# Causal mask of the first score pass: fused into the DVE row maximum instead of a second TensorE product

### What does this kernel compute?

```python
dot = jnp.einsum('bihd,bjhd->bhij', q, k)
causal = jnp.triu(jnp.ones((T, T), dtype=bool), k=1)
dot = jnp.where(causal, -jnp.inf, dot)
att = jax.nn.softmax(dot, axis=-1)
out = jnp.einsum('bhij,bjhd->bihd', att, v).reshape(B, T, E)
```

### What was edited?

A diagonal block gets its first product only. DVE adds a row of 512 values, 384 zeros followed by the triangle, as far as the block is wide, and takes the maximum in the same operation, which also writes the sums as bf16 into one of two scratch tiles. Ahead of it stand a wait that the scratch tile of two blocks before is free, and a semaphore increment (`apart`, one `sem_inc` on a semaphore that nobody waits for). The other 16 blocks of a unit keep the plain reduction.

```diff
-        maskq = sb("maskq", [P, P], BF16)
+        mask_row = sb("mask_row", [P, CH])
+        shifted = [sb(f"shifted{n}", [P, CH], BF16) for n in range(2)]
...
                 dve.wait_ge(top_scores, NB * u + n + 1)
-                nc.vector.reduce_max(top[:, h, col:col + 1], ps_top[n % BANKS][:, 0:w], AX.X).then_inc(top_taken, 1)
+                if j0 + w == (i + 1) * P:
+                    dve.wait_ge(top_taken, BANKS + NB * u + n - 1)
+                    apart(dve, passed)
+                    nc.vector.tensor_tensor_reduce(shifted[n % 2][:, 0:w], ps_top[n % BANKS][:, 0:w], mask_row[:, CH - w:], 1.0, 2 * NEG,
+                                                   ALU.add, ALU.max, top[:, h, col:col + 1]).then_inc(top_taken, 1)
+                else:
+                    nc.vector.reduce_max(top[:, h, col:col + 1], ps_top[n % BANKS][:, 0:w], AX.X).then_inc(top_taken, 1)
...
                 pe.wait_ge(top_taken, NB * u + n + 1)
-                diagonal = j0 + w == (i + 1) * P
-                done = nc.tensor.matmul(ps_top[n % BANKS][:, 0:w], q6[g][:, h, i * P:(i + 1) * P], k6[g][:, h // 2, j0:j0 + w],
-                                        start=True, stop=not diagonal)
-                if diagonal:
-                    done = nc.tensor.matmul(ps_top[n % BANKS][:, w - P:w], identb[:, :], maskq[:, :], start=False, stop=True)
-                done.then_inc(top_scores, 1)
+                nc.tensor.matmul(ps_top[n % BANKS][:, 0:w], q6[g][:, h, i * P:(i + 1) * P], k6[g][:, h // 2, j0:j0 + w],
+                                 start=True, stop=True).then_inc(top_scores, 1)
```

More of the change, by code:

```diff
@@ L469, in attend @@
         xs_cleared = sem("xs_cleared")
-        FILLS = 2 + 1
+        FILLS = 3 + 1
         CLEAR = HALVES * STEPS * CT // UNITS
@@ L679, in batch @@
                             scale_o(u, u + 1, 0, CPB * u + 2)
-            for dst, col in ((identb, C_ID), (maskq, C_MQ)):
-                nc.vector.tensor_copy(dst[:, :], cst[:, col:col + P]).then_inc(consts_ready, 1)
+            nc.vector.tensor_copy(identb[:, :], cst[:, C_ID:C_ID + P]).then_inc(consts_ready, 1)
+            nc.vector.memset(mask_row[:, 0:CH - P], 0.0).then_inc(consts_ready, 1)
+            nc.vector.tensor_copy(mask_row[:, CH - P:], cst[:, C_MQ:C_MQ + P]).then_inc(consts_ready, 1)
+            dve.wait_ge(consts_ready, FILLS)
             dve.sem_inc(top_taken, BANKS)
```

### Where does the old version spend its time?

The page is one execution under the profiler, slowest core; times in us unless marked ns, Lnnn a source line. Parts: engine busy times, 40 slices in busy tenths (PEclk is TensorE's granted clock), DMA queues, the critical chain, the costliest instruction groups (busy, mean ns, idle before and its releaser), DMA issues. The chain is left out here.

```text
span 1489.6 us, 31527 instructions
## 1 busy us (share of the span) xinstructions
PE 1023.2 (69%) x7796; PEld 628.9 (42%) x7796; DVE 927.6 (62%) x2750; ACT 756.6 (51%) x1623; POOL 687.5 (46%) x748
## 2 busy tenths in 40 slices
PE   6517999799979999975644340799989988730000
PEld 3202444344434444324533240688878767620000
DVE  1759888588758888606669891344436666545444
ACT  4430777477757777763212020688878767630000
POOL 9100222122222222213237777777747777347775
PEclk9868999899989999995557575899999999975555
DMA  3583143333333343312159271799999988752221
GB/s 118 188 240 100 39 151 102 98 97 98 98 98 97 121 155 86 104 40 57 54 124 218 77 181 49 218 299 299 302 265 289 280 246 252 207 145 66 67 67 48
DMA packets 291824, 217.41 MB, mean 146 GB/s; under 512 B 63013, under 2 KB 264457, under 8 KB 291721
## 3 DMA queue, kind: packets, MB, share of 16 engines
q1 hardware_dynamic: 263432, 136.48, 33.3%
q0 software_dynamic: 28288, 79.73, 17.7%
HBM read 96.33 MB, written 119.54 MB: 145 GB/s over the span
## 5 line engine op out<-in xcount | busy, mean ns | idle before, releaser
L642 DVE TENSOR_REDUCE top<-ps_top 128x1 f32<-128x512 f32 (+3 forms) x768 | 378.4, 551 | 87.6 <-PE ps_top L711 66.1
L605 ACT ACTIVATE prob<-ps_s 128x512 f32<-128x512 f32 (+3 forms) x768 | 334.7, 494 | 165.7 <-PE ps_s L719 148.5
L708 PE MATMUL ps_top<-k,q 128*128 128x512 bf16 (+3 forms) x768 | 244.5, 339 | 40.7 <-POOL oT L551 27.8
L719 PE MATMUL ps_s<-q,k 128*128 128x512 bf16 (+3 forms) x768 | 241.1, 336 | 24.9 <-ACT prob L605 13.8
L1476 DVE TENSOR_SCALAR w_st<-w_all 128x192 f32 x640 | 139.0, 278 | 184.4 <-PE ps_d L1558 135.3
L576 POOL TENSOR_SCALAR_AFFINE_SELECT prob<-prob 128x512 f32<-128x512 f32 x128 | 81.6, 638 | 240.5 <-ACT prob L605 240.5
L1558 PE MATMUL ps_d<-w_st,hT 128*128 128x128 f32 x1280 | 189.8, 292 | 0.0
L1558 PEld LDWEIGHTS ps_d<-w_st,hT 128*128 128x128 f32 x1280 | 158.9, 195 | 28.4 <-issue 28.4
L734 PE MATMUL ps_o<-prob,v_now 128*32 128x512 f32 (+3 forms) x1536 | 163.4, 504 | 3.4 <-ACT oT L593 3.4
L1439 POOL DMA_INDIRECT first_rows<-expert_out,idx_out x128 | 128.7, 1005 | 53.6 <-issue 41.0
L1183 POOL DMA_INDIRECT expert_in<-x_tok,idx_in x128 | 126.9, 992 | 54.9 <-issue 41.5
(11 more groups left out here) (184 smaller groups left out, 1218.5 us busy)
## 6 DMA issues: line engine op xcount, KB each, us to landing
expert_in<-zeros POOLq DMA_DIRECT2D x16, 2560.0 KB, 13.8
xg<-expert_in SPq DMA_DIRECT2D x160, 256.0 KB
expert_out<-y SPq DMA_DIRECT2D x160, 256.0 KB
o_tok<-L_ffn_w_down SPq DMA_DIRECT2D x32, 320.0 KB
q<-q_split SPq DMA_DIRECT2D x32, 224.0 KB
k<-k_split SPq DMA_DIRECT2D x32, 224.0 KB
o_tok<-L_ffn_w_gate SPq DMA_DIRECT2D x16, 320.0 KB
expert_in<-x_tok,idx_in POOLq DMA_INDIRECT x256
```

Of the source, the lines that this page charges most:

```text
L605: act.activation(prob[:, k % PROBS, 0:n], ps_s[k % BANKS][:, 0:n], ACT.Exp).then_inc(prob_ready, 1)
L642: nc.vector.reduce_max(top[:, h, col:col + 1], ps_top[n % BANKS][:, 0:w], AX.X).then_inc(top_taken, 1)
L708: done = nc.tensor.matmul(ps_top[n % BANKS][:, 0:w], q6[g][:, h, i * P:(i + 1) * P], k6[g][:, h // 2, j0:j0 + w], start=True, stop=not dia ...
L719: nc.tensor.matmul(ps_s[k % BANKS][:, 0:n], k6[g][:, h // 2, j * P:(j + 1) * P], q6[g][:, h, (c + 1) * CH - n:(c + 1) * CH], start=True, s ...
```

### What were the times without the change?

| | before |
|---|---|
| time, median of 3 runs | 1483.3 us (1480.45 to 1493.09) |
| span of the profiled execution, its own time | 1489.6 us |
| PE busy over the span | 1023.2 us (69%) |
| DVE busy over the span | 927.6 us (62%) |
| ACT busy over the span | 756.6 us (51%) |
| mask products (L711), 512 | 112.7 us |
| first-pass reductions (L642), 768 | 378.4 us |

### What did the forecast say?

The prediction took DVE to set the pace in some stretches of attention and PE in the others. About +48 us of DVE work less 10 us from PE gave some +37 us, about 1520 us, range 1478 to 1556.

### Faster or slower?

The kernel now needs 0.97% more time.

The kernel became slower: 1498.53 us against 1485.81 us, both the median of 7 runs, a ratio of 1.0097 (95% interval 1.0076 to 1.0118), or about 14 us by the ratio. One run of the kernel after, 1854.02 us at a granted clock of 0.546 where the others had 0.829 to 0.838, is left out of the ratio. The forecast was 1520 us, so the direction was right and the size was not.

The account below looks back on a forecast made before the run.

Parts of the forecast that it names:

- the direction: Whole kernel: predicted slower, some +37 us; chances 0.68 slower by over 1%, 0.2 within 1%, 0.12 faster by over 1%.
- share the pace by stretches: In attention, TensorE and DVE both close to full; DVE sets the pace in some stretches, PE (TensorE) in the others.
- The cost of the fused operation: 32 reductions per unit: DVE work +4.5 us, idle time absorbs perhaps 1.5, net +3 us, about +48 us over 16 units.
- this sum of durations: Per diagonal block on DVE: 382 ns operation plus 78 ns accumulator read against about 318 for a reduction, some 140 ns more.
- What the products were worth: Mask products removed from TensorE: 1.9 us per unit, 30 us over 16 units, of which a third, 10 us, counts.
- 48 - 10: Whole kernel: about +48 us from DVE's fused operations less 10 us from removed mask products, some +37 us.
- The strongest way to the other side: On DVE: no separate read, streaming like the reduction, only PE's saving left, 1470 us; faster by over 1% had chance 0.12.

### Why the direction was right and the size wrong

**The main cause.** The kernel after is slower, by a ratio of 1.0097, because the fused operation writes a scratch tile, the scratch tile needs a second wait ahead of the operation, and in the loop that wait's count must be computed by a register operation of DVE's sequencer, 32 times a unit. With a scratch region for each block, and so without that wait, the kernel with the fused operation took 1484.99 us, 0.9996 of the time before. With the wait (and the increment behind it) put into the old kernel alone it took 1503.16 us, 1.0122. With a region for each block and a constant count in the wait, which needs no register operation, it took 1485.04 us, 1.0024 of the runs of before beside it. The wait was nearly always passed already (in 371 of 384 cases the instruction behind the register operation starts 117 to 119 ns after it); it cost the time of its issue, not of its waiting.

**How it costs.** Where the next score block is ready, DVE should start one reduction behind another. At one place in the loop, by the starts in the traces, a 128-wide reduction and the 256-wide one behind it are 208 ns apart in the kernel before, and 369 with the wait and the increment put in. The fused operations there are 473 ns apart in the kernel after, 383 with a constant count and 354 with no wait. So the register operation takes 119 ns ahead of such an operation. The next distance, from the 256-wide to a 384-wide one, is 472 ns in the kernel after and 355 with no wait, where the kernel before has 331. In those two kernels with the fused operation it is thus no longer behind a 256-wide operation than behind a 128-wide one, so DVE's sequencer sets it and not the reduction. The 354 ns without the wait are still more than the 208 of before, which fits with that kernel being level with the old one and not faster. Besides, the register operation waited for the scores, so a block that DVE was waiting for started later: 0.52 us after the start of its product, and 0.40 with the two waits in the other order, a change that alone took the kernel to 1492.96 us. The Trainium skill (Perfetto Trace Analysis, "Per-engine timelines") has an engine instruction wait in a queue of its own while the sequencer goes on, and an instruction of the sequencer alone wait in the sequencer, which takes the next one only when it is done. The trace agrees: in the loop of the kernel after the register operation starts 0.26 us after the product's start, the increment 0.12 us behind it and the fused operation another 0.15 us later, one after the other.

**What bounds the kernel there.** The prediction had TensorE and DVE share the pace by stretches, and that held as far as it went: the products put back on TensorE and the fused operation on DVE both moved the time. But it reckoned with DVE's busy time alone, and in the loop DVE's sequencer set the pace at the narrow blocks. In the last four units, where counts are constants, the change even won a little, 117.02 to 116.24 us for the four together.

**The cost of the fused operation, the step that failed.** The prediction took it from a fused compare and multiply with a sum elsewhere in the kernel, 382 ns for 160 elements and 78 ns for its accumulator read, and reckoned 140 ns more than the plain reduction for each of 512 blocks, some 72 us of DVE of which 48 would show. With the mask product, the wait and the increment in both kernels, the fused operation and its read cost 9.5 us (1512.65 against 1503.16, good to some 4 us), or 9.5 / 512 = 19 ns a block. The step that failed is this sum of durations, in both its parts. The operation streams like the reduction, 288 against 285 ns at 128 elements. And where the engine itself sets the pace its read hardly adds to it, because the records overlap:

```profile
112.62 0.69 DVE L646 CUSTOM_DVE_ANT_0 shifted<-ps_top,mask_row 128x512 bf16<-128x512 f32 x1
113.24 0.08 DVE L646 DVE_READ_ACCUMULATOR2_ANT top<- 128x1 f32 x1
113.24 0.69 DVE L649 TENSOR_REDUCE top<-ps_top 128x1 f32<-128x512 f32 x1
113.84 0.28 DVE L646 CUSTOM_DVE_ANT_0 shifted<-ps_top,mask_row 128x128 bf16<-128x128 f32 x1
```

These rows are DVE's timeline in the kernel after, start and duration first. The read starts where the next operation does. Fused operation and read together take 0.62 us from start to start, the plain reduction of the same width 0.60. The cost lies more where the sequencer sets the pace: from a 128-wide operation to a 256-wide one in the loop it is 473 ns with the fused operation and 369 with the plain one, both with the wait and the increment. Whether the read or the operation itself takes that time of the sequencer isn't shown. That there is a read at all agrees with the Trainium skill (VectorE: DVE Perf Modes, "Two Vector instructions with no wait between them"), by which an operation that writes out its accumulator is two instructions; the trace has 512 of them at 83 ns.

**What the products were worth.** The prediction said 10 us, a third of the 30 us that 512 products at 0.06 us occupy. With the products put back beside the fused operation the kernel took 1512.65 us instead of 1498.53, so they were worth 14.1 us there. The term was low by 4, which is no more than the noise of that difference.

**The wait, which the prediction left out.** The diff shows it and the sum had no term for it. It is 17.9 us on the old kernel (1503.16 against 1485.27, the increment included) and 13.5 on the new one (1498.53 against 1484.99). So the way from the kernel before, by the wait alone and the wait with the fused operation, is 1485.27 + 17.9 + 9.5 - 14.1 = 1498.5 us, where the prediction had 48 - 10; each step was measured with the earlier ones in place, so the steps add up by construction. The forecast direction came out by another term than the one it was argued from, and that is luck: without the wait, the kernel that the sum described stood level.

**The strongest way to the other side** was named as an operation that streams like the reduction and needs no separate read, with 1470 us. The first half of it came true, the second did not, and without the wait the time stood still at 1484.99 us instead of falling. (By its own term of 10 us that forecast would be 1473 us and not 1470.)

### What carries over to other kernels?

Count the sequencer's instructions ahead of an operation as a cost when its operations are short: a second wait in a loop brought a register operation, and 32 of them cost a unit of 31 us about 0.8 us here (32.01 us against 31.18 with a constant count). A scratch output that exists only because the instruction must write somewhere was cheaper here as many regions without a wait (1484.99 us) than as two in turns (1498.53). And take the price of a fused operation from starts of back-to-back operations, at narrow and at wide blocks, not from the sum of the durations of its parts.

### What was not expected of the hardware?

A wait that is nearly always passed, with its register operation and an increment beside it, cost 1.2% of the kernel (1.0122, 1.0105 to 1.0139). In the loop the register operation that computes its count costs more than the wait: a unit took 30.90 us without the wait, 31.18 with a constant count and 32.01 with a computed one. An accumulator read that is recorded with 83 ns made the distance between starts only about 20 ns longer where the engine sets the pace (0.62 against 0.60 us at 512 elements); at the narrow blocks in the loop the fused operation with this read made it 104 ns longer (473 against 369).
